# Output columns of all tokens in place of own tokens on each of eight cores, with native fp32 products at the end

### What is the reference?

```python
x = x + _L0_xattn_ref(_layernorm(x), ctx_1024, ...)
x = x + _L0_ffn_ref(_layernorm(x), ...)
x = x + _L1_xattn_ref(_layernorm(x), ctx_1024, ctx_1024, ...)
# L1 ffn; its input is _layernorm(x), x.shape (2, 1024, 256); 1024 slots
xn = rms_norm(x, gamma_x)
se = rms_norm(slot_embeds, gamma_slot)
logits = jnp.einsum('bsd,etd->bset', xn, se)
dispatch = jax.nn.softmax(logits, axis=1)            # over tokens
slots = jnp.einsum('bsd,bset->betd', xn, dispatch)
h = jax.nn.gelu(slots @ w1, approximate=False)       # 1024 x 1024
processed = h @ w2                                   # 1024 x 256
combine = jax.nn.softmax(logits.reshape(b, s, e * t), axis=-1)   # over slots
out = jnp.einsum('bnd,bsn->bsd', processed.reshape(b, e * t, d), combine)
```

### Which lines change?

Every core now makes 64 output columns for all 1,024 tokens. The inputs are rolled along the columns so that the core's 64 come first, w2 is loaded as those 64 columns only, and the output is stored transposed (two halves of 512 tokens on partitions 0 to 63 and 64 to 127). `hidden` is made transposed (hidden units on partitions, 512 slots per step). `process` applies w2 straight behind it in native fp32, giving `processed` transposed, which is transposed back. `mix` is the last product, native fp32, with exp(logits) of all tokens. The dispatch weights are normalized by GpSimd before their transposition (`scale`). The logits of all tokens are kept (l_s). ORDER is a new list throughout.

```diff
-            def hidden(m, half):
-                n, c = 2 * m + half, m // 2
...
+            def hidden(i, half):
+                n = HIDDEN_TURN[i, half]
...
+                elif n >= 2:
+                    pe_.wait_ge(g_act, n - 1)
+                pe_.wait_ge(slT_lod, 2 * half + 2)
                 for k in range(KT):
-                    last = split3(bank[4 + half], both(slT_hi, slT_lo, c * (KT * CS) + k * CS + m % 2 * P, P),
-                                  both(w1_hi, w1_lo, k * INTER + half * 512, 512), k == 0, k == KT - 1)
+                    last = split3(bank[4 + n % 2], both(w1_hi, w1_lo, k * INTER + i * P, P),
+                                  both(slT_hi, slT_lo, k * SLOTS + half * HF, HF), k == 0, k == KT - 1)
-            def mix(m, half):
-                for i in range(4 * half, 4 * half + 4):
-                    last = split3(bank[u_bank[i // 2]][:, i % 2 * GT:(i % 2 + 1) * GT], both(h_hi[m % 4], h_lo[m % 4], i * P, P),
-                                  both(e2T_hi, e2T_lo, m * GT, GT), m == 0 and i % 2 == 0, m == SM - 1 and i % 2 == 1)
...
-            def project(b):
-                for u in range(2):
-                    for i in (2 * b, 2 * b + 1):
-                        last = split3(y_bank[u][:, 0:D], both(u_hi, u_lo, i * GT + u * P, P), both(w2_hi, w2_lo, i * D, D),
-                                      i == 0, i == OC - 1)
+            def process(i):
+                pe_.wait_ge(g_act, max(HIDDEN_TURN[i, 0], HIDDEN_TURN[i, 1]) + 1)
...
+                for half in range(2):
+                    last = mm(bank[2][half * DS:(half + 1) * DS, :], w2_f[:, i * DS:(i + 1) * DS], hf[HIDDEN_TURN[i, half] % HRING][:, :],
+                              start=i == 0, stop=i == OC - 1, skip_group_check=True)
+            def topT():
...
+                for t in range(TILES):
+                    last = nc.tensor.transpose(psum[:, 2 * 512 + t * P:2 * 512 + (t + 1) * P], top[:, t * P:(t + 1) * P], ident)
+            def spread():
...
+                for i in range(2):
+                    last = mm(bank[6 + i], ones[:, :], diag[:, i * 512:(i + 1) * 512], start=True, stop=True, skip_group_check=True)
+            def res():
...
+                for t in range(TILES // 2):
+                    for th in range(2):
+                        at = (th * (TILES // 2) + t) * D
+                        last = mm(bank[3][th * DS:(th + 1) * DS, t * P:(t + 1) * P], xs[:, at:at + DS], ident, start=True, stop=True, skip_group_check=True)
+            def sums():
+                pe_.wait_ge(sum_step, SM - 1)
+                pe_.wait_ge(res_done, 1)
+                for th in range(2):
+                    last = mm(bank[3][th * DS:(th + 1) * DS, :], ones[:, 0:DS], part_sum[:, th * HF:(th + 1) * HF], start=True, stop=True, skip_group_check=True)
+            def processedT():
+                pe_.wait_ge(procT_done, 1)
...
+                for t in range(4):
+                    last = nc.tensor.transpose(bank[0][:, t * P:(t + 1) * P], procT[:, t * P:(t + 1) * P], ident)
+            def mix(q):
+                if q == 0:
+                    pe_.wait_ge(proc_done, 1)
+                    pe_.wait_ge(e2_done, SM)
+                for m in range(SM):
+                    half, t = divmod(m, 4)
+                    for th in range(2):
+                        at = th * HF + q * GT
+                        last = mm(bank[6 + q][th * DS:(th + 1) * DS, q * GT:(q + 1) * GT], proc[:, t * P + half * DS:t * P + (half + 1) * DS],
+                                  l_s(m)[:, at:at + GT], start=m == 0, stop=m == SM - 1, skip_group_check=True)
```

The other engines, GpSimd first, then ScalarE, then VectorE:

```diff
-            def w2_(i):
-                g_.tensor_tensor(quarters(w2_lo, i), quarters(w2_f, i), f(quarters(w2_hi, i)), ALU.subtract).then_inc(w2_lod, 1)
-            def own_sum():
...
+            def scale(m):
+                pool.wait_ge(l_rec, m + 1)
+                g_.tensor_scalar(ef[m % 3][:, :], ef[m % 3][:, :], sc["rcol"][:, m:m + 1], None, ALU.mult).then_inc(l_norm, 1)
+            def part(m):
+                pool.wait_ge(e2_done, m + 1)
...
+                before = part_sum[:, :] if m >= 2 else l_s(0)
+                g_.tensor_tensor(part_sum[:, :], before, l_s(m), ALU.add).then_inc(sum_step, 1)

-                a_.activation(own_l[:, m * GT:(m + 1) * GT], pair(("L", m))[:, 0:GT], ACT.Copy, scale=sc["rss"][:, m:m + 1]).then_inc(l_own, 1)
+                a_.activation(l_s(m), pair(("L", m)), ACT.Copy, scale=sc["rss"][:, m:m + 1]).then_inc(l_own, 1)
-                if n >= 2:
-                    act.wait_ge(g_lo, n - 1)
-                a_.activation(hf[half][:, :], bank[4 + half], ACT.Gelu, scale=sc["rcol"][:, m:m + 1]).then_inc(g_act, 1)
-            def mix(b):
-            def own_split(i):
...
+                a_.activation(hf[n % HRING][:, :], bank[4 + n % 2], ACT.Gelu).then_inc(g_act, 1)
+            def e2(m):
+                act.wait_ge(own_shift, m + 1)
+                a_.activation(l_s(m), l_s(m), ACT.Exp).then_inc(e2_done, 1)

-                v_.tensor_copy(h_hi[m % 4][:, part], hf[half][:, :]).then_inc(g_hi, 1)
-                low(h_lo[m % 4][:, part], hf[half][:, :], h_hi[m % 4][:, part], g_lo)
-                low(e2T_lo[:, half], own_l[:, half], e2T_hi[:, half], e2_lod)
+            def top_of(m):
+                v_.tensor_tensor(top[:, :], before, l_s(m), ALU.max).then_inc(top_done, 1)
+            def shift(m):
+                dve.wait_ge(spread_psum, 1)
+                v_.tensor_tensor(l_s(m), l_s(m), psum[:, 6 * 512:8 * 512], ALU.add).then_inc(own_shift, 1)
...
+                    v_.tensor_tensor(y[:, part], bank[6 + q][:, part], rec[:, part], ALU.mult).then_inc(y_mul, 1)
+                    v_.tensor_tensor(y[:, part], y[:, part], resT[:, part], ALU.add).then_inc(y_ready, 1)
```

The last part of the new ORDER:

```diff
+T_out.6 T.7 top.7 T_out.7 hidden_out.0.0 hidden.0.0 hidden.1.0 hidden_out.1.0 topT_out S_out.2 topT hidden.2.0 shift.0
+hidden.3.0 shift.1 hidden_out.2.0 spread S.3 ld_w.3.3 e2.0 res shift.2 hidden.0.1 hidden.1.1 hidden.2.1 ld_w.3.2 e2.1 shift.3
+hidden.3.1 part.2 ld_slot e2.2 S_out.3 process.0 shift.4 part.3 hidden.4.0 e2.3 ld_slotT hidden_out.3.0 process.1
+hidden_out.0.1 shift.5 process.2 res_out process.3 hidden_out.1.1 hidden_out.2.1 hidden_out.3.1 e2.4 hidden.4.1 e2.5 hidden.5.0
+shift.6 hidden.5.1 e2.6 hidden.6.0 hidden.6.1 shift.7 hidden.7.0 hidden_out.4.0 ld_w.3.0 hidden_out.4.1 hidden_out.5.0
+hidden.7.1 process.4 hidden_out.5.1 hidden_out.6.0 part.4 part.5 process.5 part.6 process.6 process.7 part.7 hidden_out.6.1
+e2.7 hidden_out.7.0 processedT sums hidden_out.7.1 ld_w.3.1 sums_out mix.0 procT_out mix.1 proc_out finish
```

More of the change, by code:

```diff
@@ L41 @@
 CHUNKS = SLOTS // CS
+DS = D // GROUPS
+HF = 512
+HRING = 8
 LN_EPS, NORM_EPS = 1e-5, 1e-12
@@ L75 @@
[L75 to L84, removed]
+ORDER = """rstd.A.0 bias warm.0 warm.5 warm.3 warm.2 keys stats.A.0 aggr.A.0 stats.A.1 warm.1 warm.4 keys_out normed.A.0 fuse.0.0 values
@@ L98 @@
 PAIR_BANK = (2, 4, 6)
+HIDDEN_TURN = {s[1:]: n for n, s in enumerate(s for s in STEPS if s[0] == "hidden")}
+PAIR_LAST = {b: [u for u in PAIR_USERS if PAIR_OF[u] == b][-1] for b in range(3)}
 assert [PAIR_OF[u] for u in (("L", 0), ("L", 1), ("L", 2), ("L", 7), ("T", 6), ("T", 7))] == [1, 2, 0, 1, 2, 0]
@@ L183, in build @@
         slot_s = place("slot_s", SM * D, 183)
[L186 to L191, removed]
+        l_tile = [place(f"l_s{i}", 4 * TOKENS, kb) for i, kb in enumerate((129, 61))]
+        top = place("top", TOKENS, 163)
+        diag = place("diag", TOKENS, 167)
         e_hi = [place(f"e_hi{i}", TILES * CS, 77 + 8 * i, F32R) for i in range(2)]
@@ L196, in build @@
         w1_f = place("w1_f", KT * INTER, 117)
[L197 to L201, removed]
-        ef = [place(f"ef{i}", TOKENS, 171 + 4 * i) for i in range(3)]
[L203 to L208, removed]
+        w2_f = place("w2_f", OC * DS, 125)
+        slT_hi = place("slT_hi", KT * SLOTS, 145, F32R)
+        slT_lo = place("slT_lo", KT * SLOTS, 153, F32R)
+        ef = [place(f"ef{i}", TOKENS, 171 + 4 * i) for i in range(3)]
+        hf = [place(f"hf{i}", HF, 187 + 2 * i) for i in range(HRING)]
+        resT = place("resT", HF, 205)
+        procT = place("procT", HF, 207)
+        proc = place("proc", HF, 209)
+        rec = place("rec", HF, 211)
+        y = place("y", HF, 213)
+        part_sum = place("part_sum", TOKENS, 215)
         packs = {}
@@ L251, in build @@
         slot_sq, slot_rs, gg_ready, se_hid, se_lod = (sem(n) for n in ("slot_sq", "slot_rs", "gg_ready", "se_hi_done", "se_lo_done"))
-        w1_hid, w1_lod, w2_hid, w2_lod, warmed = (sem(n) for n in ("w1_hi_done", "w1_lo_done", "w2_hi_done", "w2_lo_done", "warmed"))
+        w1_hid, w1_lod, warmed = (sem(n) for n in ("w1_hi_done", "w1_lo_done", "warmed"))
         xT_psum, z_hid, xT_hid, xT_lod, xTA_done, xTL_done = sem("xT_psum"), sem("z_hi_done"), sem("xT_hi_done"), sem("xT_lo_done"), sem("xTA_done"), sem("xTL_done")
@@ L308, in quarters, with l_s, slot_chunk, wait_pair_free @@
```

(174 more changed lines are left out.)

147 lines of the change are left out of this document (41 added, 106 removed).

### What did one profiled run look like?

The page is one execution under the profiler, slowest core; times in us unless marked ns, Lnnn a source line. Parts: engine busy times, 40 slices in busy tenths (PEclk is TensorE's granted clock), DMA queues, the critical chain, the costliest instruction groups (busy, mean ns, idle before and its releaser), DMA issues.

```text
span 211.6 us, 3842 instructions; the slowest of 8 cores (209.0 to 211.6 us)
## 1 busy us (share of the span) xinstructions
PE 203.6 (96%) x1540; PEld 180.7 (85%) x1540; DVE 118.0 (56%) x261; ACT 93.3 (44%) x163; POOL 37.0 (18%) x52
## 2 busy tenths in 40 slices
PE   8999969999999999998999999999999999999994
PEld 8996858888888878766988899999889999999894
DVE  0025488278785777557555745864497456240651
ACT  3003130223474664568317597444666674130340
POOL 5003103010622412133600204000000000019000
PEclk9999999999999999999999999999999999999999
DMA  6899899996000001400320000000000000000001
GB/s 166 288 320 250 245 349 337 342 339 245 0 3 2 0 3 26 173 3 0 110 91 0 0 3 0 0 3 0 0 0 5 0 0 3 0 2 0 3 0 50
DMA packets 4917, 17.78 MB, mean 84 GB/s; under 512 B 546, under 2 KB 930, under 8 KB 4388
## 3 DMA queue, kind: packets, MB, share of 16 engines
q1 hardware_dynamic: 4900, 17.54, 25.3%
HBM read 17.28 MB, written 0.26 MB: 83 GB/s over the span
## 4 chain that ended last, share of the span: by engine, by line
PE 81%; DMA 8%; SPq 4%; DVE 3%; ACT 2%; issue 1%; POOL 1%; DVEq 0%; ACTq 0%
PE psum L291 17%; PE psum L293 17%; PE psum L292 17%; PE psum L1033 10%; DMA bo_s<-in_bo 8%; PE psum L1095 4%; PE psum L1169 3%; PE psum L897 3%; PE psum L911 2%; PE psum L1022 2%; SPq L329 1%; PE psum L1124 1%; PE psum L1003 1%; SPq L332 1%; PE psum L1075 1%
## 5 line engine op out<-in xcount | busy, mean ns | idle before, releaser
L1033 PE MATMUL psum<-w12r 128*128 128x256 f32 x128 | 30.0, 381 | 0.0
L1033 PEld LDWEIGHTS psum<-w12r 128*128 128x128 f32 x128 | 23.5, 190 | 3.0
L576 ACT ACTIVATE hf<-psum,small 128x512 f32<-128x512 f32 x16 | 10.8, 688 | 22.7 <-PE psum L293 21.2
L291 PE MATMUL psum<-e_lo,xn_hi 128*128 128x256 f32 x64 | 18.3, 285 | 0.0
L291 PE MATMUL psum<-e2T_lo,h_hi 128*128 128x256 f32 x64 | 18.2, 284 | 0.0
L621 DVE BATCH_NORM_STATS2 small<-xs 128x6 f32<-128x256 f32 x32 | 11.9, 413 | 11.3 <-DMA xs<-in_x 11.0
L293 PE MATMUL psum<-e2T_hi,h_hi 128*128 128x256 f32 x64 | 18.1, 283 | 0.0
L292 PE MATMUL psum<-e2T_hi,h_lo 128*128 128x256 f32 x64 | 18.1, 283 | 0.0
L293 PE MATMUL psum<-e_hi,xn_hi 128*128 128x256 f32 x64 | 18.1, 283 | 0.0
L292 PE MATMUL psum<-e_hi,xn_lo 128*128 128x256 f32 x64 | 18.1, 283 | 0.0
L427 POOL TENSOR_TENSOR w_lo<-w_f,w_hi 128x512 fp32r<-128x512 f32 x4 | 5.5, 1397 | 68.8 <-ACT w_hi L448 68.8
(11 more groups left out here) (197 smaller groups left out, 518.2 us busy)
## 6 DMA issues: line engine op xcount, KB each, us to landing
w12r<-in_fw SPq DMA_DIRECT2D x16, 512.0 KB, 16.7
w_f<-in_w SPq DMA_DIRECT2D x2, 1024.0 KB, 5.3
xs<-in_x SPq DMA_DIRECT2D x4, 256.0 KB, 12.0
se_f<-in_slotT SPq DMA_DIRECT2D x1, 1024.0 KB, 18.1
slot_s<-in_slot SPq DMA_DIRECT2D x1, 1024.0 KB, 20.1
wk0s<-in_wk SPq DMA_DIRECT2D x1, 512.0 KB, 6.0
wv0s<-in_wv SPq DMA_DIRECT2D x1, 512.0 KB, 8.2
wq0s<-in_wq0T SPq DMA_DIRECT2D x1, 512.0 KB, 9.8
```

The costliest lines, as they stand in the source:

```text
L291: nc.tensor.matmul(outp, lhs[0], rhs[1], start=start, stop=False, skip_group_check=True)
L576: a_.activation(hf[half][:, :], bank[4 + half], ACT.Gelu, scale=sc["rcol"][:, m:m + 1]).then_inc(g_act, 1)
L1033: last = mm(bank[5][:, m * D:(m + 1) * D], w12r[g % WBUFS][:, w1c + m * P:w1c + (m + 1) * P], w12r[g % WBUFS][:, w2c:w2c + D], start=c == ...
```

### What were the times without the change?

| what | before |
|---|---|
| time, median of 3 runs | 213.01 us (212.59 to 213.66) |
| span of the profiled execution, slowest core (4) | 211.6 us |
| spans of the eight cores | 209.0 to 211.6 us |
| TensorE busy | 203.6 us (96%) |
| VectorE busy | 118.0 us (56%) |
| ScalarE busy | 93.3 us (44%) |
| GpSimd busy | 37.0 us (18%) |
| TensorE's share of the chain that ended last | 81% |
| granted TensorE clock, every core | 1.000 |
| HBM read | 17.28 MB |

### Did it help?

The kernel now needs 2.8% less time.

The changed kernel takes 207.28 us (median of 4 runs, 206.86 to 208.41) against 213.02 us (212.59 to 213.66): ratio 0.972, 95% interval 0.969 to 0.975. A second set of runs of the same two kernels, on another chip, gave 0.974 (0.969 to 0.979). Ratios with an interval compare undisturbed runs alone; on the third chip, where experiments 1, 4, 5 and 6 ran, the cores of one die had a mean granted clock of 0.97 to 0.99 in almost every run of every kernel, the kernel before among them, so there the medians of all runs and the stages are compared.

A forecast was written before the change was run, and what follows sets the result against it. TensorE, busy for 96% of the span, was taken to set the pace: 213.0 - 11 (TensorE's saving) + 4.5 (given back at the end and in ScalarE stalls) = 206.5 us, between 201 and 212.

The forecast's parts named there:

- The price of two halves side by side: Process and last product: two 64-column native products run at once, 0.43 us per pair, 6.9 us for each product.
- The sum of TensorE's work: TensorE behind the slot sums: about 29.5 us removed, 18.6 us added, a saving of 11 us.
- the rival: 64-column groups don't overlap: process, mix, sums and residual take 31 us, not 15.6; kernel near 222 us; slower: 0.09.
- The chain at the end: Kernel's end: last Gelu, two evictions and transposes, with only the sums running, leave about 2.5 us uncovered.
- ScalarE's stalls: Wider exponentials, more table changes and only two banks for hidden products: 2 us of stalls.
- The stage of the logits: Logits to first slot sum: no term of its own; all TensorE savings were said to lie behind the slot sums.
- The order ahead of the logits: Steps before the first logits product: the new order was taken as neutral, with no time put on it.

The follow-up runs named there:

- experiment 1: Changed kernel with the last product's loops swapped, so one half's eight products follow each other: 215.11 us against 215.95 us of the kernel before.
- experiment 4: Changed kernel without GpSimd's normalization of the dispatch weights: 208.97 us against 215.95 us of the kernel before (0.968).
- experiment 5: Changed kernel with eight native products of ones filling the pause ahead of the second transposition: 209.61 us against 215.95 us of the kernel before (0.971).
- experiment 6: Kernel before with the new order up to the first logits product, old order behind it: 216.12 us against 215.95 us unedited.

### Why was the prediction right?

**Main cause.** The kernel is faster by 2.8% (207.28 against 213.02 us) because the last products cost less on the engine that sets the pace. In the changed kernel they take 7.6 us (hidden units x w2) and 6.9 us (x exp(logits)); the split products they replace took 5.8 and 23.0 us. Two things make this up. Applying w2 first leaves 64 columns for the large product with exp(logits), so that by the shapes the two products hold 134 million multiply-adds per core in place of 335 million; that is arithmetic, and no run tests it alone. And native fp32 products 64 columns wide use the array well only two at once, on different columns of TensorE. That was tested: with both halves put on the same 64 columns, the same products took 14.2 and 13.8 us and the kernel 221.5 us, slower than before the change. Without the overlap, fewer multiply-adds bring nothing.

The Trainium skill, TensorE: Matmul & The Clock Gate, section "Why this matters for your kernels", says that products with few output columns run at once when their outputs start in different column groups. The traces agree: 13.8 us became 6.9 us.

**The price of two halves side by side: right.** The prediction priced such a pair as one full-width product. It read the overlap from an older stage, where 8 native products on four column groups took 1.07 us. That was the step on which the sign hung, and the pairs cost what it said, 0.43 us for 256 columns.

**The sum of TensorE's work: somewhat too good.** The prediction took 29.5 us away and put 18.6 us in, a saving of 11 us. The removed products took 29.7 us. (It called 192 of them products with the second weights; they were hidden units x exp(logits), and only the 48 of the projection applied w2. The sum is the same.) The new ones take: hidden x w2 7.6, last product 6.9, sums 0.9, residual about 1.1, spread 1.4, transposes 0.8 + 0.6, together 19.3 us. The products that stayed take another 1.5 us more, mostly beside changes of kind, a term that the sum didn't have. TensorE's work from the slot sums on fell from 85.1 to 76.3 us, by 8.8 us.

**The price of the rival: about right.** The prediction gave "near 222 us" if the halves don't overlap. With the overlap gone from the two large products the kernel took 221.5 us; the small sums and the residual still overlapped there, and by the prediction's own terms they would have added 1.8 us more.

**The chain at the end: too dear.** The prediction put 2.5 us on the last Gelu, two evictions and the transposes. TensorE paused for 0.7 us: the last Gelu ran under the products of earlier hidden tiles, the second eviction under the sums. The output's multiply and add bring 0.4 us more behind the last product.

**ScalarE's stalls: too dear.** 2 us were put on the exponentials, their table loads and the two banks. TensorE waited 0.4 us for a Gelu there, and 0.5 us for VectorE's low part of the slots.

**The stage of the logits: left out.** The prediction followed TensorE's products at the end and said that all of the change lies behind the slot sums. Two things lie ahead of them: GpSimd's scaling of each tile (2.85 us for the first ones) between the exponential and the transposition, and ScalarE's copy of four times as many logits. The stage grew from 26.2 to 27.7 us, and to 29.3 us where the granted clock fell behind the pause (0.54 and 0.60 over 4 us). Without the scaling it took 26.9 us, and the stage behind it 0.8 us less; so the scaling costs 1.6 us. The other 0.7 us of the logits fit the copy, for which TensorE then waits, but no run tests that.

**The order ahead of the logits: not neutral in the traces.** The first logits product starts 1.6 us earlier (median of the cores, 96.2 to 94.6 us); a 1.8 us wait for the attention weights is gone. With only this part of the order changed in the old kernel, most cores were 1.3 to 1.5 us shorter but the time did not change (216.12 against 215.95 us). Whether it reaches the metric stays open.

So the mechanism was right and the closeness of 206.5 to 207.3 us is partly luck. TensorE's work gave 8.8 us and not 11; the chain, the stalls and the multiply and add behind it took 0.7 + 0.9 + 0.4 us and not 4.5; the scaling's second 0.8 us, 1.5 to 3.1 us in the logits and 1.6 us of gain at the start were not in the sum.

### What carries over to other kernels?

When a product has at most 64 output columns, put two of them on different halves of the output partitions and alternate them; price the pair as one full-width product, and check that price on a stage of the kernel that already does it. Add something for every change between kinds of products: here they held most of 1.5 us. Then walk through every engine whose tile became wider, also ahead of the place where the products change: here one elementwise step on GpSimd, put between an exponential and the transposition that waits for it, gave back 1.6 of the 8.8 us that TensorE's work lost. Look at the granted clock behind a pause as well: on 8 of 32 cores it fell behind one of 1.74 us, and the stage took 1.6 us more. That the pause brought the fall is likely, not shown.

### What did the runs show of the hardware?

- Halves that don't alternate still overlap at each change of half: 32 products on 64 columns took 11.4 us when eight of one half followed eight of the other, 6.9 us alternating, 13.8 us on the same columns.
- GpSimd multiplied a 128x1024 fp32 tile by one scalar per partition in 2.85 us at best and 4.1 us at most (3.2 us in the mean of eight), and added two such tiles in 2.4 us. The Trainium skill, GPSIMD Engine Reference, section "4.1 Engine selection", has work with one input at roughly line rate and only work with two inputs about twice slower than VectorE. For two inputs the trace agrees: 2.4 us on GpSimd against 1.2 us on VectorE for tiles of that size. For one tile and a scalar per partition it does not: even 2.85 us is more than the two-tile operation takes, and the measurement decides.
- A reciprocal of 128x512 values took VectorE 3.4 us, where other fp32 work of that size took 0.7 us. It cost nothing only because the first half of the last product (3.5 us) ran beside it, with 0.2 us to spare:

```profile
L833 DVE RECIPROCAL rec<-psum 128x512 f32<-128x512 f32 x1 | 3.4, 3358 | 23.6 <-PE psum L1227 23.6
```

- The same pause of 1.74 us was followed by a lower granted clock on some cores and not on others of one execution; where it was, the stage took 1.6 us more, of which 0.7 us came back in the next on three of the four cores.
- The products beside a change of kind take longer from start to start: 0.34 in place of 0.23 us for a split product of 512 columns behind a 64-column native one, 0.52 in place of 0.12 us for one of 256 columns behind the full-width spread.
